# Keeping the second weight matrix in its own place: one load instead of two, and a new order of the whole program

## The chip, the cores and the metric

The kernel runs on one core of a Trainium2 chip. The metric is the device time of one execution in microseconds (us); lower is better. The engines are named as in the profile: PE (TensorE, its weight loads PEld), DVE (VectorE), ACT (ScalarE), POOL (GpSimd) and SP (SyncE), which issues the DMAs.

## The reference

The kernel is one block of a gated cross-attention model on 32 batches of 64 channels by 512 columns.

```
def attn(Q, K, V):                       # Q = layernorm(x), K = V = ctx
    q, k, v = Wq @ Q + bq, Wk @ K + bk, Wv @ V + bv     # 32, 32 and 64 channels
    att = softmax(einsum('bcn,bcm->bnm', q, k), axis=-1)  # 512 x 512 per batch
    return gamma * einsum('bcm,bnm->bcn', v, att) + V

def ffn(x):                              # x = layernorm(...), DIM 512, INTER 1792
    inter = x @ c1_w.T @ c2_w.T          # rank 16
    idx = argmax(inter in blocks of 32)  # 56 chosen rows for each token
    h = relu(einsum('bkm,bm->bk', w1[idx], x))
    return einsum('bk,bkm->bm', h, w2t[idx])

x = x + tanh(g_xattn[0]) * attn(layernorm(x), ctx, ctx)
x = x + tanh(g_ffn[0]) * ffn(layernorm(x))
```

The argmax has to come out as in full precision, so nearly every matmul is made from a high and a low half of its operands.

## The kernel before

**Tiling.** Two batches lie on the 128 partitions and make a pair; there are 16 pairs. Two pairs make a tile of 256 tokens for the feed-forward part; there are 8 tiles. The 1792 rows of w1 and of w2 (w2t) are 14 blocks of 128 rows, which the code numbers by `u`.

**A pair** goes through these steps, each a small function on one engine: `load` (SP), `stats` (DVE), `power` (POOL), `xn` and `xn_high` (ACT), `xn_low` (POOL), `ctx_high` (ACT) and `ctx_low` (POOL), `proj_q`, `proj_k`, `proj_v` (PE) and their halves (`q_high` on ACT, `q_low` on DVE and so on; `v_scale` finds the scale of v on DVE). Four times follow `energy` (PE, two matmuls into one of two PSUM banks, `ring`), `energy_max` (DVE), `energy_exp` (ACT, two activations), `p_high` (ACT), `p_low` (DVE), and `turn_high` and `turn_low`, DMAs of SP that transpose the two halves of the exponentials. The bodies of all four are indexed, so that `p_low` 1 3 is the last one of pair 1. `weigh_high` and `weigh_low` (PE) multiply by v, `normed` (DVE) divides by the row sums, `residual` (POOL) adds, `res_stats` (DVE) and `res_power` (POOL) make the second layernorm, `y` and `y_high` (ACT) and `y_low` (POOL) its halves, `turn_x2` (SP) transposes them. `rank` (PE) multiplies by c1, `rank_high` (ACT) and `rank_low` (DVE) split the result, and four times `mask` (PE) multiplies by c2 and `pick` (DVE, a reduction and a comparison, in that order) finds the largest of each 32. `turn_mask` (SP) transposes the mask.

**A tile** has 14 `up` blocks on PE (each a matmul that adds the mask, L1107, and twelve more of 256 columns), with `relu` (ACT) and `h_low` (DVE) for each two blocks, then for each pair 14 `down` blocks of three matmuls, `res_sum` and `store` (DVE) and `send` (SP). The first `up` of a tile waits for the masks of both its pairs.

**Weights.** w1 is scaled row by row: `w1_sum` (ACT), `w1_scale` (DVE), `w1_high` (ACT), `w1_low` (DVE or POOL), and `turn_w1` (SP) transposes both halves into `w1s`. w2 is scaled with one factor for the whole matrix, so its split has to wait for all its sums: `w2_sum` for 14 blocks (ACT), `w2_largest` (DVE, three small instructions), `w2_all` (POOL, a reduction over the partitions with `partition_all_reduce`), `w2_scale` (DVE), and then per block `w2_high` (ACT) and `w2_low` (seven blocks on DVE in one instruction, seven on POOL in two). The first `down` of tile 0 waits for all the low halves. Weight blocks come in through a staging tile `stage` of `SLOTS` = 6 blocks, by `load_weights`: numbers 0 to 13 are w1, 14 to 27 are w2 for the sums, and 28 to 41 are w2 again, for the split, because a staging block is overwritten after its sum. A load waits until the block six back has been used up (`wait_weights`).

**Order.** The order of the work is written out by hand. Tables give each step a number (`PAIR_TABLES`, `TILE_TABLES`, `WEIGHT_ITEMS`); `plan` shifts a pair's or tile's numbers by `PAIR_AT` or `TILE_AT` and sorts everything into one list. Every engine walks the same list (`walk`) and runs the steps that are its own, in that order, each after semaphore waits of its own. A waiting step holds up everything behind it on its engine.

```
def walk(steps):
    ...
    for _, name, *args in plan():
        if name in steps:
            steps[name](*args)
```

Of the kernel before, what the change touches and what calls it, by code (L numbers as in the profile page):

```python
# [44 lines left out]
PAIR_FIRST = [(-351.82, "power"), (-346.43, "ctx_high"), (-345.73, "stats"), (-338.18, "xn"),  # L45
              (-289.49, "stats_sum"), (-288.36, "ctx_low"), (-281.55, "proj_k"), (-237.64, "xn_high"),
              (-223.18, "z_ctx"), (-221.75, "xn_low"), (-194.81, "proj_q"), (-152.03, "q_high"),
              (-149.07, "k_high"), (-146.89, "q_low"), (-139.39, "k_low"), (-138.84, "proj_v"),
              (-119.13, "v_scale"), (-115.75, "z_add"), (-113.87, "energy", 0), (-100.75, "v_high"),
              (-96.96, "energy_max", 0), (-96.33, "v_low"), (-89.06, "energy_exp", 0), (-86.61, "energy", 1),  # L50
              (-85.02, "p_high", 0), (-77.56, "energy_max", 1), (-68.77, "energy", 2), (-66.08, "turn_v"),
              (-63.55, "p_low", 0), (-60.56, "energy_exp", 1), (-54.09, "turn_high", 0), (-50.91, "energy_max", 2),
              (-49.57, "p_high", 1), (-39.07, "turn_low", 0), (-38.16, "p_low", 1), (-26.5, "energy_exp", 2),
              (-22.55, "load"), (-14.76, "turn_low", 1), (-9.7, "energy", 3), (-7.95, "p_high", 2),
              (-6.31, "energy_max", 3), (-5.63, "energy_exp", 3), (-2.37, "turn_high", 1), (4.43, "recip"),
              (6.19, "p_high", 3), (8.24, "p_low", 2), (9.31, "turn_high", 2), (18.81, "recip_out"),
              (25.45, "turn_high", 3), (31.35, "weigh_high"), (32.41, "turn_low", 2), (34.56, "p_low", 3),
              (39.49, "recip_in"), (41.37, "turn_low", 3), (47.57, "weigh_low"), (63.64, "normed"),
              (72.46, "residual"), (73.28, "res_stats"), (73.33, "res_power"), (77.99, "y"), (78.07, "res_sum"),
              (78.11, "y_high"), (83.38, "y_low"), (87.37, "turn_x2"), (98.17, "rank"), (110.41, "rank_high"),  # L60
              (111.35, "rank_low"), (113.76, "mask", 0), (118.67, "pick", 0), (124.85, "mask", 1),
              (142.08, "pick", 1), (144.2, "mask", 2), (159.46, "pick", 2), (163.3, "mask", 3),
              (164.18, "pick", 3), (171.54, "turn_mask")]

PAIR_SECOND = [(-162.29, "stats"), (-162.12, "z_ctx"), (-159.21, "stats_sum"), (-150, "power"), (-92.22, "xn"),
               (-92.17, "ctx_high"), (-87.86, "xn_high"), (-86.9, "xn_low"), (-78.44, "proj_q"),
               (-72.58, "ctx_low"), (-70.57, "q_high"), (-69.92, "proj_k"), (-65.81, "z_add"), (-60.91, "q_low"),
               (-55.08, "proj_v"), (-47.4, "k_high"), (-43.45, "load"), (-38.42, "v_scale"), (-37.32, "k_low"),
               (-37.23, "v_high"), (-34.6, "energy", 0), (-33.49, "energy_max", 0), (-31.05, "energy_exp", 0),
               (-30.5, "v_low"), (-27.49, "p_high", 0), (-24.59, "energy", 1), (-24.37, "p_low", 0),  # L70
               (-24.07, "energy_max", 1), (-18.92, "turn_low", 0), (-17.73, "energy", 2),
               (-17.03, "energy_exp", 1), (-14.57, "energy_max", 2), (-11.91, "turn_high", 0),
               (-7.21, "energy_exp", 2), (-6.69, "p_high", 1), (-6.25, "energy", 3), (6.31, "turn_high", 1),
               (6.69, "p_high", 2), (6.8, "p_low", 1), (22.55, "energy_max", 3), (22.92, "turn_high", 2),
               (24.73, "energy_exp", 3), (25.52, "recip"), (33.83, "p_low", 2), (41.06, "turn_low", 1),
               (43.62, "recip_out"), (43.77, "turn_v"), (44.34, "p_high", 3), (45.07, "p_low", 3),
               (47.64, "turn_high", 3), (49.61, "turn_low", 2), (55.72, "turn_low", 3), (59.47, "weigh_high"),
               (60.84, "recip_in"), (63.81, "weigh_low"), (70.11, "normed"), (73.77, "residual"),
               (74.72, "res_stats"), (76.16, "res_sum"), (78.69, "res_power"), (79.11, "y_high"), (83.52, "y"),
               (85.8, "y_low"), (85.97, "turn_x2"), (90.85, "rank"), (91.1, "rank_high"), (94.3, "rank_low"),  # L80
               (95.05, "mask", 0), (97.21, "pick", 0), (97.6, "mask", 1), (98.02, "pick", 1), (98.17, "mask", 2),
               (102.6, "pick", 2), (107.7, "mask", 3), (108.62, "pick", 3), (111.48, "turn_mask")]

# [1099 lines left out]
```

## Time and profile before

| what | value |
|---|---|
| three runs | 558.83, 558.98, 562.45 us; median 558.98 us |
| the profiled execution | 560.13 us, span 558.0 us, mean granted PE clock 0.926 |
| PE busy | 474.6 us (85%), 3140 instructions |
| PEld busy | 297.5 us (53%) |
| DVE busy | 424.8 us (76%) |
| ACT busy | 336.4 us (60%) |
| POOL busy | 183.6 us (33%) |
| DMA queue q1 | 78.68 MB, 66.8% of 16 engines' span |

The span is the time between the first and the last recorded event of the profiled execution; the time beside it is that of the same execution as the device reports it. The shares of busy time are averages over a first stretch, in which the weights are prepared and the first pairs run, and the rest.

### The profile page before, as it was taken

The page shows a single profiled execution, that of the slowest core. Times are in us where ns is not written, and L with a number is a line of the kernel's source. Part 1 is how long each engine was busy: PE and PEld are TensorE (multiplying, and loading weights), DVE is VectorE, ACT ScalarE, POOL GpSimd, SP SyncE. Part 2 cuts the span into 40 slices and gives each one's busy share as a digit, 9 for nine tenths or more (in the row PEclk, how much of TensorE's full clock was granted, in tenths as well). Part 3 has the DMA queues.
Part 4 walks back from the last instruction along what each step waited for, and adds up shares of the span by engine and source line. Part 5 has one row for each costly group of instructions (what it writes and reads, how often), then busy time and mean ns, then how long its engine had stood idle before and what let it go on. Part 6 is the DMA issues. An engine that isn't in the chain of part 4 may idle for free.

```text
span 558.0 us, 9301 instructions
## 1 busy us (share of the span) xinstructions
PE 474.6 (85%) x3140; PEld 297.5 (53%) x3140; DVE 424.8 (76%) x647; ACT 336.4 (60%) x624; POOL 183.6 (33%) x179
## 2 busy tenths in 40 slices
PE   2305535189999999999999999999999999999997
...
GB/s 241 215 195 219 183 252 189 140 189 209 172 143 151 158 144 129 154 140 142 126 157 122 161 118 165 122 160 115 150 78 184 94 153 76 168 73 37 20 1 38
DMA packets 220095, 79.27 MB, mean 142 GB/s; under 512 B 205584, under 2 KB 206224, under 8 KB 220048
## 3 DMA queue, kind: packets, MB, share of 16 engines
q1 hardware_dynamic: 220048, 78.68, 66.8%
...
## 4 chain that ended last, share of the span: by engine, by line
PE 61%; DVE 10%; DMA 8%; issue 6%; SPq 6%; ACT 5%; POOL 3%; DVEq 0%; POOLq 0%; ACTq 0%
PE psF L1126 8%; PE psF L1128 7%; PE psF L1127 7%; PE psF L1110 7%; PE psF L1111 6%; PE psF L1112 6%; PE psA L1057 4%; SPq L483 4%; PE ring L1040 3%; PE ring L1008 3%; DMA pt<-ph 3%; PE psM L1092 2%; DMA w1s<-w 2%; PE psF L1107 2%; PE psA L1067 2%
## 5 line engine op out<-in xcount | busy, mean ns | idle before, releaser
L1110 PE MATMUL psF<-x,w1s 128*128 128x256 f16 x448 | 122.3, 273 | 0.0
L1111 PE MATMUL psF<-x,w1s 128*128 128x256 f16 x448 | 122.1, 273 | 0.0
L1112 PE MATMUL psF<-x,w1s 128*128 128x256 f16 x448 | 122.1, 273 | 0.0
L688 ACT ACTIVATE pe<-ring,nmax 128x512 f32<-128x512 f32 x128 | 86.1, 679 | 17.2 <-DVE nmax L867 17.2
L1126 PE MATMUL psF<-w2h,hh 128*128 128x512 f16 x224 | 85.6, 382 | 0.9 <-DVE hl L973 0.9
L877 DVE SCALAR_TENSOR_TENSOR ph<-pe,ph 128x1024 f16<-128x1024 f32 x64 | 81.9, 1280 | 5.5 <-ACT ph L699 3.2
L867 DVE TENSOR_REDUCE nmax<-ring 128x2 f32<-128x1024 f32 x64 | 78.0, 1219 | 9.9 <-PE ring L1040 9.4
L1127 PE MATMUL psF<-w2h,hl 128*128 128x512 f16 x224 | 84.9, 379 | 0.0
L1128 PE MATMUL psF<-w2l,hh 128*128 128x512 f16 x224 | 84.9, 379 | 0.0
L699 ACT ACTIVATE ph<-pe 128x1024 f16<-128x1024 f32 x64 | 67.3, 1052 | 1.6 <-DMA pt<-ph 0.7
L747 ACT ACTIVATE hh<-psF 128x512 f16<-128x512 f32 x56 | 33.0, 590 | 57.7 <-PE psF L1112 57.5
L1040 PE MATMUL ring<-ks,qs 128*128 128x512 f32 x128 | 49.9, 476 | 12.1 <-ACT pe L688 8.9
L973 DVE SCALAR_TENSOR_TENSOR hl<-psF,hh 128x512 f16<-128x512 f32 x56 | 38.3, 684 | 26.1 <-ACT hh L747 26.1
L559 POOL TENSOR_TENSOR xs<-xn,xs 128x512 fp32r<-128x512 f32 x16 | 20.4, 1274 | 95.9 <-ACT xs L655 95.8
L1110 PEld LDWEIGHTS psF<-x,w1s 128*128 128x128 f16 x448 | 43.9, 98 | 11.4 <-issue 5.5
L573 POOL TENSOR_TENSOR res<-att,res 128x512 f32<-128x512 f32 x16 | 20.6, 1288 | 88.2 <-DVE att L889 88.2
L927 DVE TENSOR_TENSOR eq<-psM,bmax 128x496 fp8e4<-128x496 f32 x64 | 39.2, 613 | 10.4 <-DVE bmax L920 3.4
L1111 PEld LDWEIGHTS psF<-x,w1s 128*128 128x128 f16 x448 | 43.9, 98 | 5.5
L1112 PEld LDWEIGHTS psF<-x,w1s 128*128 128x128 f16 x448 | 43.8, 98 | 5.0
L920 DVE TENSOR_REDUCE bmax<-psM 128x16 f32<-128x512 f32 x64 | 39.4, 615 | 7.9 <-PE psM L1092 7.4
L1092 PE MATMUL psM<-c2s,ts 128*128 128x512 f32 x64 | 32.9, 514 | 11.6 <-DVE eq L927 9.4
L1126 PEld LDWEIGHTS psF<-w2h,hh 128*128 128x128 f16 x224 | 21.8, 97 | 35.5 <-issue 17.2
...
## 6 DMA issues: line engine op xcount, KB each, us to landing
...
pt<-ph SPq DMA_TRANSPOSE x128, 3.2
...
```

The source lines that it names most:

```text
L688: act(pe[:, n % ESLOTS, k, :], bank(7 * p + 3 + i)[:, k, :], ACT.Exp, bias=nmax[:, n % 4, k:k + 1], accum_out=ssum[:, p % 4, col:col + 1]) ...
L699: act(ph[:, n % HSLOTS, 0, :, :], pe[:, n % ESLOTS, :, :], ACT.Copy, scale=PSC).then_inc(s_phi, 1)
L867: eng.tensor_reduce(nmax[:, n % 4, :], bank(7 * p + 3 + i)[:, :, :], AX_X, ALU.max, negate=True).then_inc(s_emax, 1)
L877: eng.scalar_tensor_tensor(out=ph[:, n % HSLOTS, 1, :, :], in0=pe[:, n % ESLOTS, :, :], scalar=PSC, in1=ph[:, n % HSLOTS, 0, :, :], op0=AL ...
L1040: last = mm(bank(r)[:, k, :], qs[:, p % 2, b, n:n + P], ks[:, p % 2, b, :], start=True, stop=True)
L1092: mm(psM[:, 0:hi - lo], ts[:, :], c2s[:, lo:hi], start=True, stop=True).then_inc(s_mps, 1)
L1110: mm(o, w1s[:, 0, c, cols], xh, start=False, stop=False)
L1111: mm(o, w1s[:, 1, c, cols], xh, start=False, stop=False)
L1112: last = mm(o, w1s[:, 0, c, cols], xl, start=False, stop=(c == NC - 1))
L1126: mm(o, hh[:, u, cols], w2h[:, u, :], start=(u == 0), stop=False)
L1127: mm(o, hl[:, u, cols], w2h[:, u, :], start=False, stop=False)
L1128: last = mm(o, hh[:, u, cols], w2l[:, u, :], start=False, stop=(u == NU - 1))
```

## The change

w2 is loaded once. Its 14 blocks come in as fp32 into a new tile `w2s`, of 16 places with the size of one high and one low half each; block u is put two places (`SPARE`) behind the place of its own halves, and `w2_raw` is the view of it as fp32. `w2_high` u writes the first half of place u, `w2_low` u the second. Since the fp32 of block u-2 lies in place u, `w2_high` u now waits for `w2_low` u-2. `load_weights` 14 to 27 wait for nothing, and each has a semaphore of its own (`s_w2in`); 28 to 41 are gone. Staging is for w1 alone and has 5 blocks. `c1_scale` gets a wait for the second group of small loads. All order tables are new: all their numbers differ, and so do the shifts. The lines of the tables tell a reader nothing; one of each kind stands in the diff.

```diff
-SLOTS = 6
+SLOTS = 5
+SPARE = 2
...
-PAIR_AT = [0.09, 76.36, 141.33, 205.59, 270.19, 334.27, 397.69, 462.17, 525.17, 590.32, 654.26, 719.12, 782.29,
+PAIR_AT = [-22.22, 88.28, 166.74, 247.87, 329.82, 409.64, 490.05, 571.68, 652.42, 734.19, 815.68, 897.45, 977.88,
...
-        w2h, w2l = sb("w2h", [P, NU, N], F16), sb("w2l", [P, NU, N], F16)
+        w2s = sb("w2s", [P, NU + SPARE, 2, N], F16)
...
+        s_w2in = [sem(f"w2in{u}") for u in range(NU)]
...
-        def wait_weights(eng, n):
-
-            u = n % NU
-            if n < NU:
-                w1_split(eng, u)
-            elif n < 2 * NU:
-                eng.wait_ge(s_w2mx, u + 1)
-            else:
-                eng.wait_ge(s_w2lp if u in POOL_LOW else s_w2lo, low_count(u))
+        def w2_raw(u):
+
+            return w2s[:, u + SPARE, :, :].rearrange("p h n -> p (h n)").bitcast(F32)
+
+        def w2_split(eng, u):
+
+            eng.wait_ge(s_w2lp if u in POOL_LOW else s_w2lo, low_count(u))
...
-            wloads = [(w1, u) for u in range(NU)] + [(w2, u) for u in range(NU)] * 2
-
             def load_weights(n):
-                if n < len(wloads):
-                    src, u = wloads[n]
+                u = n % NU
+                if n < NU:
                     if n >= SLOTS:
-                        wait_weights(eng, n - SLOTS)
-                    eng.dma_start(stage[:, n % SLOTS, :], src[u]).then_inc(s_w[n % SLOTS], 16)
+                        w1_split(eng, n - SLOTS)
+                    eng.dma_start(stage[:, n % SLOTS, :], w1[u]).then_inc(s_w[n % SLOTS], 16)
+                elif n < 2 * NU:
+                    eng.dma_start(w2_raw(u), w2[u]).then_inc(s_w2in[u], 16)
...
             def w2_low(u):
                 if u in POOL_LOW:
-                    sl, k = stage[:, (2 * NU + u) % SLOTS, :], low_count(u)
+                    sl, k = w2_raw(u), low_count(u)
                     eng.wait_ge(s_w2hi, u + 1)
                     eng.tensor_scalar(sl, sl, w2scale[:, u:u + 1], None, ALU.mult).then_inc(s_w2sc, 1)
                     eng.wait_ge(s_w2sc, k)
-                    eng.tensor_tensor(w2l[:, u, :], sl, w2h[:, u, :], ALU.subtract).then_inc(s_w2lp, 1)
+                    eng.tensor_tensor(w2s[:, u, 1, :], sl, w2s[:, u, 0, :], ALU.subtract).then_inc(s_w2lp, 1)
...
             def w2_sum(u):
-                n = NU + u
-                eng.wait_ge(s_w[n % SLOTS], 16 * (n // SLOTS + 1))
+                eng.wait_ge(s_w2in[u], 16)
                 eng.wait_ge(s_w1sum, NU)
                 wait(eng, s_w2mx, u)
-                act(junk[:, 0, :], stage[:, n % SLOTS, :], ACT.Abs, saturate=False, accum_out=w2max[:, u:u + 1]).then_inc(s_w2mx, 1)
+                act(junk[:, 0, :], w2_raw(u), ACT.Abs, saturate=False, accum_out=w2max[:, u:u + 1]).then_inc(s_w2mx, 1)
...
             def w2_high(u):
-                n = 2 * NU + u
-                eng.wait_ge(s_w[n % SLOTS], 16 * (n // SLOTS + 1))
+                eng.wait_ge(s_w2in[u], 16)
                 eng.wait_ge(s_gc, 7)
-                act(w2h[:, u, :], stage[:, n % SLOTS, :], ACT.Copy, scale=w2scale[:, u:u + 1]).then_inc(s_w2hi, 1)
+                if u >= SPARE:
+                    w2_split(eng, u - SPARE)
+                act(w2s[:, u, 0, :], w2_raw(u), ACT.Copy, scale=w2scale[:, u:u + 1]).then_inc(s_w2hi, 1)
...
             def c1_scale():
+                eng.wait_ge(s_more, 16 * NMORE)
...
                     eng.wait_ge(s_w2hi, u + 1)
-                    eng.scalar_tensor_tensor(out=w2l[:, u, :], in0=stage[:, (2 * NU + u) % SLOTS, :],
-                                             scalar=w2scale[:, u:u + 1], in1=w2h[:, u, :], op0=ALU.mult,
+                    eng.scalar_tensor_tensor(out=w2s[:, u, 1, :], in0=w2_raw(u),
+                                             scalar=w2scale[:, u:u + 1], in1=w2s[:, u, 0, :], op0=ALU.mult,
                                              op1=ALU.subtract).then_inc(s_w2lo, 1)
```

The matmuls of `down` read the two halves from `w2s` in the place of `w2h` and `w2l`; that is the rest of the diff.

Three places show how the tables move instructions. The lines of the changed kernel are one to three lower than those of the kernel before.

On POOL, behind the reduction of `w2_all` (L605, its two rows), before: `ctx_low` (L553), `residual` 1 (L573), the `power` of pair 3 (L543, L545), `res_power` 1 (L582, L584) and `y_low` 1 (L590).

```order
L605 ISA
L605 ISA gmax<-gmax 128x1
L553 ISA
L553 TENSOR_TENSOR cs<-ct,cs 128x512
L573 TENSOR_TENSOR res<-att,res 128x512
L543 TENSOR_TENSOR rstd<-rstd,half 128x1
L545 TENSOR_SCALAR rstd<-mv,rstd 128x1
L582 TENSOR_TENSOR rrstd<-rrstd,half 128x1
L584 TENSOR_SCALAR rrstd<-rmv,rrstd 128x1
L590 TENSOR_TENSOR yh<-y,yh 128x512
```

The same rows of the changed kernel, which end with the first `w2_low` of POOL (L610, L612).

```order
L603 ISA
L603 ISA gmax<-gmax 128x1
L571 ISA
L571 TENSOR_TENSOR res<-att,res 128x512
L551 TENSOR_TENSOR cs<-ct,cs 128x512
L580 TENSOR_TENSOR rrstd<-rrstd,half 128x1
L582 TENSOR_SCALAR rrstd<-rmv,rrstd 128x1
L588 TENSOR_TENSOR yh<-y,yh 128x512
L610 TENSOR_SCALAR w2s<-w2s,w2scale 128x512
L612 TENSOR_TENSOR w2s<-w2s 128x512
```

`residual` 1 has moved ahead of `ctx_low` 3, and the `power` of pair 3 is no longer between them and `res_power` 1.

On DVE, from `rank_low` 0 (L909) on, before: the first `pick` of pair 0 (L920, L927), `k_low` and `q_low` of pair 2 (L841, L834), `p_low` 1 3 (L877), `v_scale` 2 (L851 to L856) and the begin of `w2_largest` (L945, L947).

```order
L909 SCALAR_TENSOR_TENSOR ts<-psM,rinv,ts 128x128
L920 TENSOR_REDUCE bmax<-psM 128x16
L927 TENSOR_TENSOR eq<-psM,bmax 128x8x62
L841 SCALAR_TENSOR_TENSOR ks<-ring,bkc,ks 32x1024
L834 SCALAR_TENSOR_TENSOR qs<-ring,bqc,qs 32x1024
L877 SCALAR_TENSOR_TENSOR ph<-pe,ph 128x1024
L851 TENSOR_REDUCE vsc<-ring 128x1
L853 TENSOR_SCALAR vsc<-vsc 128x1
L855 RECIPROCAL vsc<-vsc 128x1
L856 TENSOR_TENSOR vsc<-vsc,gated 128x1
L945 TENSOR_SCALAR rinv<-rexp 128x14
L947 TENSOR_TENSOR w2q<-w2max,rinv 128x14
```

The same rows of the changed kernel, in which `p_low` is L876 and L882 is the reciprocal of pair 1's row sums.

```order
L840 SCALAR_TENSOR_TENSOR ks<-ring,bkc,ks 32x1024
L833 SCALAR_TENSOR_TENSOR qs<-ring,bqc,qs 32x1024
L919 TENSOR_REDUCE bmax<-psM 128x16
L926 TENSOR_TENSOR eq<-psM,bmax 128x8x62
L882 RECIPROCAL rec<-ssum 128x8
L919 TENSOR_REDUCE bmax<-psM 128x16
L926 TENSOR_TENSOR eq<-psM,bmax 128x8x62
L850 TENSOR_REDUCE vsc<-ring 128x1
L852 TENSOR_SCALAR vsc<-vsc 128x1
L854 RECIPROCAL vsc<-vsc 128x1
L855 TENSOR_TENSOR vsc<-vsc,gated 128x1
L876 SCALAR_TENSOR_TENSOR ph<-pe,ph 128x1024
```

`p_low` 1 3 now stands behind two picks of pair 0, the reciprocal and `v_scale` 2; `w2_largest` follows it.

On ACT, around `rank_high` 1 (L719 before, L717 after), with what each instruction waits for: `w2_high` (L743, L741), `p_high` (L699, L697), `energy_exp` (L688, L686) and `xn` and `xn_high` of pair 3 (L650, L655). Before:

```order
L743 ACTIVATE w2h<-stage,w2scale 128x512 [waits gchain,w0]
L699 ACTIVATE ph<-pe 128x1024 [waits pth10,exp]
L688 ACTIVATE pe,ssum<-ring,nmax 128x512 [waits plo,emax]
L688 ACTIVATE pe,ssum<-ring,nmax 128x512
L719 ACTIVATE ts<-psM,c1m 128x128 [waits mps,rps]
L743 ACTIVATE w2h<-stage,w2scale 128x512 [waits gchain,w1]
L650 ACTIVATE xn<-xt,rstd 128x512 [waits xlo,nmr]
L655 ACTIVATE xs<-xn 128x512 [waits qps,xn]
```

And of the changed kernel:

```order
L741 ACTIVATE w2s<-w2s,w2scale 128x512 [waits w2lo,gchain,w2in2]
L697 ACTIVATE ph<-pe 128x1024 [waits pth10,exp]
L686 ACTIVATE pe,ssum<-ring,nmax 128x512 [waits plo,emax]
L686 ACTIVATE pe,ssum<-ring,nmax 128x512
L741 ACTIVATE w2s<-w2s,w2scale 128x512 [waits w2lp,gchain,w2in3]
L717 ACTIVATE ts<-psM,c1m 128x128 [waits mps,rps]
L741 ACTIVATE w2s<-w2s,w2scale 128x512 [waits w2lo,gchain,w2in4]
L697 ACTIVATE ph<-pe 128x1024 [waits pth11,exp]
```

The waits for w0, w1 (the staged blocks) have become waits for w2in2 and so on and for the low halves, w2lo (of DVE) or w2lp (of POOL); `rank_high` 1 now stands behind such a wait of `w2_high` 3.

## Rows read from the trace of the kernel before

**Rows 1.** Page: busy tenths of PE in 40 slices of 13.95 us.

```profile
PE   2305535189999999999999999999999999999997
```

**Rows 2.** Timeline of PE: start, us, instruction, idle before and what ended it.

```profile
120.80 3.59 PE L1057 MATMUL psA<-pt,vt 128*64 128x512 f16 x16
...
126.45 0.28 PE L1107 MATMUL psF<-eqt,tieb 128*128 128x256 fp8e4 x1
```

**Rows 3.** Tile w2l: form x count: ns min/median/max, first and last start.

```profile
L1128 PE MATMUL psF<-w2l,hh x224: 379/379/379, 158.5 to 554.2; 128*128 128x512 f16 x112
L614 POOL TENSOR_TENSOR w2l<-stage,w2h x7: 1155/1160/1489, 109.6 to 154.3; 128x512 f16<-128x512 f32 x7
```

**Rows 4.** Windows, late stretch: length, busy us (instructions) of PE, PEld, DVE, ACT, POOL.

```profile
460.00:500.00 40.00, 37.95 (x294) 26.16 (x294) 27.77 (x43) 17.62 (x33) 8.62 (x9) 1.00 0.51 105
```

**Rows 5.** Timeline of POOL, around the all-reduce.

```profile
90.65 0.38 POOL L605 PARTITION_ALL_REDUCE gmax<-gmax  x1 [5.45 <-DVE gmax L949]
99.09 1.27 POOL L553 TENSOR_TENSOR cs<-ct,cs 128x512 fp32r<-128x512 f32 x1 [8.06 <-issue]
100.44 1.26 POOL L573 TENSOR_TENSOR res<-att,res 128x512 f32<-128x512 f32 x1
...
106.64 1.15 POOL L590 TENSOR_TENSOR yh<-y,yh 128x512 f16<-128x512 f32 x1 [1.69 <-ACT y L705]
```

**Rows 6.** Timeline of DVE, the same time.

```profile
83.33 0.68 DVE L927 TENSOR_TENSOR eq<-psM,bmax 128x496 fp8e4<-128x496 f32 x1
...
86.77 1.23 DVE L877 SCALAR_TENSOR_TENSOR ph<-pe,ph 128x1024 f16<-128x1024 f32 x1
...
90.20 0.17 DVE L949 TENSOR_REDUCE gmax<-w2q 128x1 f32<-128x14 f32 x1
...
94.97 1.14 DVE L889 SCALAR_TENSOR_TENSOR att<-psA,vsc,rows 128x512 f32<-128x512 f32 x1 [0.71 <-issue]
```

**Rows 7.** Waits of the DMA queue, 0 to 126 us: total, times, longest.

```profile
SPq L483 <- DVE ph L877: 10.7, 4, 4.9
...
SPq L449 <- DVE w L939: 0.9, 1, 0.9
```

**Rows 8.** Lines, 32 to 126 us: count | busy us, mean ns | idle.

```profile
L688 ACT ACTIVATE pe<-ring,nmax 128x512 f32<-128x512 f32 x20 | 13.5, 678 | 10.0 <-DVE nmax L867 10.0
...
L731 ACT ACTIVATE junk<-stage 128x512 fp8e4<-128x512 f32 x14 | 8.7, 619 | 0.3
...
L834 DVE SCALAR_TENSOR_TENSOR qs<-ring,bqc,qs 32x1024 fp32r<-32x1024 f32 x3 | 3.8, 1281 | 1.5 <-ACT qs L668 1.4
...
L559 POOL TENSOR_TENSOR xs<-xn,xs 128x512 fp32r<-128x512 f32 x3 | 3.8, 1272 | 2.3 <-ACT xs L655 2.2
...
L668 ACT ACTIVATE qs<-ring,bqc 128x1024 fp32r<-128x1024 f32 x3 | 3.3, 1108 | 1.2 <-PE ring L1008 1.2
```

**Rows 9.** Timeline of ACT, three places.

```profile
35.77 0.72 ACT L737 ACTIVATE w<-stage,rscale 128x512 f16<-128x512 f32 x1 [1.93 <-DMA w1s<-w]
...
47.40 1.05 ACT L699 ACTIVATE ph<-pe 128x1024 f16<-128x1024 f32 x1
...
72.97 0.80 ACT L712 ACTIVATE yh<-res,rrstd 128x512 f16<-128x512 f32 x1
```

**Rows 10.** Timeline of DVE at c2_low.

```profile
74.01 2.96 DVE L759 TENSOR_TENSOR c2s<-hl,c2s 128x1792 fp32r<-128x1792 f32 x1
```

**Rows 11.** Timeline of PE, 76 to 93 us.

```profile
79.17 0.31 PE L1081 MATMUL psM<-x,c1h 128*128 128x128 f16 x1
...
82.38 1.22 PE L1008 MATMUL ring<-xs,wqh 64*128 64x512 f32 x4
83.40 0.63 PE L1008 MATMUL ring<-xs,wql 64*128 64x512 f32 x2
86.77 0.76 PE L1027 MATMUL ring<-cs,wvh 128*128 128x512 f32 x1 [2.75 <-DVE qs L834]
...
89.04 0.63 PE L1092 MATMUL psM<-c2s,ts 128*128 128x512 f32 x1
```

More of the change, by code:

```diff
@@ L42 @@
 RES = 6
[L45 to L82, printed above, removed]
@@ L184 @@
-TILE_TABLES = [TILE_FIRST] + [TILE_ITEMS] * 6 + [TILE_LAST]
-TILE_AT = [212.28, 325.18, 452.54, 581.58, 709.62, 838.57, 969.54, 1730.58]
-WEIGHT_ITEMS = [(-452.51, "w1_sum", 0), (-301.73, "w1_sum", 1), (-233.13, "w1_scale", 0), (-233, "more_casts"),
[19 rows of a table removed]
-                (55.69, "load_weights", 16), (56.96, "load_weights", 17), (57, "w1_high", 13),
-                (57.38, "w2_sum", 2), (63.53, "w1_low", 13), (69.28, "load_weights", 18), (69.84, "w2_sum", 3),
-                (70.46, "load_weights", 19), (73.58, "load_weights", 20), (77.63, "w2_sum", 4),
[3 rows of a table removed]
-                (116.57, "load_weights", 25), (116.87, "load_weights", 26), (119.73, "load_weights", 27),
-                (120.39, "w2_sum", 10), (129.41, "w2_sum", 11), (132.03, "w2_sum", 12), (133.97, "w2_all"),
-                (135.85, "w2_sum", 13), (136.39, "w2_largest"), (137.95, "load_weights", 28),
-                (138.6, "load_weights", 29), (140.36, "load_weights", 30), (149.04, "w2_scale"),
[4 rows of a table removed]
-                (189.35, "load_weights", 35), (190.68, "w2_low", 2), (193.7, "load_weights", 36),
[5 rows of a table removed]
-                (237.14, "load_weights", 40), (237.66, "load_weights", 41), (240.48, "w2_high", 12),
-                (246.47, "w2_low", 12), (246.57, "w2_low", 11), (246.81, "turn_w1", 13), (252.09, "w2_high", 13),
-                (256.6, "w2_low", 13)]
```

185 lines of the change are left out of this document (112 added, 73 removed), and 113 rows, old and new, of tables (TILE_FIRST, TILE_ITEMS, TILE_LAST, WEIGHT_ITEMS).

## The prediction

> **What bounds the kernel now.** I read the page's slices first. TensorE (PE) is between 0 and 5 tenths busy for eight slices, some 112 us, 8 tenths in the ninth, and nearly full from there to the end [rows 1]. The timeline of PE shows the turn: `weigh_high` of pair 2 runs at 120.80, and at 126.45 the first matmul of tile 0's `up` starts (L1107) [rows 2]. After that PE goes on to 554.2, where its last matmul starts [rows 3], some 428 us with hardly a hole; the stretch with the widest ones, around the last pair, still has 37.95 of 40 us busy [rows 4]. So the time is the start of that `up`, plus PE's remaining work, which the change does not touch, plus the holes. Vector (DVE), Scalar (ACT), GpSimd (POOL) and the DMA queue (SP) matter only as far as they set the moment 126.45 or open new holes.
>
> What sets 126.45 is read backwards. Tile 0 needs the masks of pairs 0 and 1. Pair 1's `residual` waits on POOL: the all-reduce of `w2_all` starts at 90.65 and is recorded with 0.38, but POOL's next instruction starts 8.06 after its end, at 99.09; that one is `ctx_low` of pair 3 (1.27), and only then comes `residual` 1, 100.44 to 101.70, and later `y_low` 1, up to 107.79 [rows 5]. Its input was ready long before: `normed` 1 ran at 94.97 and took 1.14 [rows 6]. And `w2_all` waits for `w2_largest`, which ended on DVE at 90.37, shortly after `p_low` 1 3 (86.77 to 88.00) [rows 6].
>
> **The change part by part.**
>
> *Fourteen loads gone.* The second pass over w2 goes, some ten of its loads before 126.45 by my count along SP's order. On SP they would matter if SP were what others wait for. It is not: the loads' longest own wait is 0.9 us, while SP waits 10.7 us in all for DVE's `p_low` [rows 7]. I take 0, hidden behind SP's waits for the engines. If that cover were not there, ten issues would come back at about 0.5 each (estimate), 5 us: a rival. The Trainium skill ("Perfetto Trace Analysis", section What "DMA-bound" means) counts a kernel as DMA-bound when the issuing sequencer's track is solid with DMA slices; by that, fewer issues would be the gain. The waits just named speak against it here.
>
> *w2 kept as fp32.* `w2_sum`, `w2_high` and `w2_low` read and write the same shapes at another address: 0.
>
> *Five staging blocks, the wait in `c1_scale`.* w1's loads wait for the block five back. Behind it are SP's first transposes; it is part of the lead below. `more_casts`, earlier on DVE, already waits for the same semaphore: 0.
>
> *New waits.* `w2_high` u waits for `w2_low` u-2, and behind it on ACT stand, in the order shown, `rank_high` 1 and later `relu`. For `w2_high` 3 that is POOL's first low half, right behind `y_low` 1: two instructions, of which the second takes 1.16 [rows 3], in all some 3 us (estimate). `rank` 1 needs after the same `y_low` the transpose and its own matmuls; that path is longer now as well. I take 0; bounds 0 to 2 us.
>
> *The new order, first 50 us.* On ACT, 44 items of the table stand ahead of `p_high` 0 3 before and 34 after. Ten fewer: net four sums (0.62 each [rows 8]), three `w1_high` (0.72), a `q_high` (1.11) and two of 0.6 to 0.8 (estimate), together 7.1 us; `p_high` 0 3 ran at 47.40, for 1.05 [rows 9]. `normed` 0 also no longer queues behind a `p_low`, two `energy_max` and a `w1_low`; against that `c2_low` (2.96 [rows 10]) now stands between `normed` 0 and `res_stats` 0. I take the end of `rank` 0, now 79.17 + 0.31 = 79.48 [rows 11], to be 8 us earlier, 71.4; bounds 0 and 8 us.
>
> *From `rank` 0 to `p_low` 1 3.* Here the lead is spent. `p_low` 1 3 moves on DVE behind the first two `pick`s and `v_scale` 2. ACT's `y` pair ends at 73.77 now [rows 9], 5.7 before `rank` 0, so at 65.7 after. Then twelve ACT instructions stand before `xn_high` 2 is done: five sums (3.1), two `w1_high` (1.4), two `energy_exp` of two at 0.68 (2.7), a `p_high` (1.05), `xn` as `y` 0.80, `xn_high` as a sum 0.62: 9.7, up to 75.4. Then one after another: `xn_low` 1.27, `proj_q` 2 1.65 (82.38 to 84.03), `q_high` 1.11, `q_low` 1.28, then `proj_v` 2, `energy` 2 0 and `mask` 0 1 on PE 2.90 (86.77 to 89.67) [rows 8, 11], `pick` 0 1 1.5 (its second half is 0.68, the first alike), `v_scale` 1.1 (estimate: a reduce like that of a pick and three small ones) and `p_low` 1.23 [rows 6]: 12.1. With about 0.1 for each of seven hand-overs (estimate) `p_low` 1 3 ends at 88.2. It ends at 88.00 now: nothing is left of the lead.
>
> *From there to `up`.* `w2_largest` follows directly, 0.6, then 0.28 to the all-reduce: 89.1. POOL's next comes 8.44 later, as from 90.65 to 99.09 [rows 5]: 97.5. It is now `residual` 1, since `ctx_low` 3 stands behind it: 98.8 instead of 101.70, 2.9 us earlier. `normed` 1 must be done by 97.5; it follows `p_low` 1 3 by some 8 us, as now (88.00 to 96.11). `ctx_low` 3, 1.27, fits between `residual` and `res_power`, which waits for DVE's statistics meanwhile. From the end of `y_low` 1 to `up` it is 126.45 - 107.79 = 18.66, with the same rounds of `mask` and `pick`. So `up` starts 2.9 us earlier. `energy` 3 0, two matmuls, moves behind the first matmuls of `up` and gives back some 0.5 (estimate). Net -2.4. The bounds, by the lead: with 0 us of it `p_low` 1 3 ends 8 us later and the net is +5.6; if the hand-over in the middle does not cost it, the net is -7.5.
>
> The Trainium skill ("GPSIMD Engine Reference", section 2.1 Instruction dispatch) says that the first call of a freshly loaded POOL kernel pays about 6 us of code loading that no instruction shows. The hole here is 8.06 and stands behind the call. With 6 us in its place `residual` 1 would be bounded by `normed` 1, near 96.3, and the net would be about -3.6, 555.4 us.
>
> *The rest.* Between the masks and `up`, and round the `energy` banks, PE's order keeps the same distances to within 1 to 2 us in each tile, so I take the holes as they are.
>
> The profiled execution took 560.13 us with a span of 558.0, 2.1 around it; the median of the three runs is 558.98. The difference of -2.4 to -2.5 on the span is put on the median: 556.5.
>
> **The rivals.**
>
> 1. *The lead is lost early: slower.* The mechanism is the place of `p_low` 1 3. If `rank` 0 ends at 79.5 as now, the chain of 12 us behind it still stands, the largest and the all-reduce start 8 us later, and `up` at 126.45 - 2.9 + 8.1 = 131.7: 564.7 us. It turns slower from the point where `rank` 0 ends later than about 74. For it: at 35.77 ACT had waited 1.93 for a transpose of w1 [rows 9], and fewer staging blocks may add such waits. Against: the ten instructions are gone from ahead of `p_high` 0 3 whatever the waits.
>
> 2. *The lead survives.* If `xn` 2 or the picks come sooner than in my row, `up` starts up to 8 us earlier: 551.4. For it: the hand-overs are an estimate, and PE's three pieces need not follow each other as they do now. Against: the 9.7 on ACT is work without a gap.
>
> 3. *SP was the bound after all.* Ten issues less on the queue: 556.5 less 3 to 5, some 553. Against it the waits [rows 7].
>
> 4. *The holes close.* From 460 to 500 PE misses 2.05 us [rows 4], and I put about as much elsewhere (estimate). The new order puts `h_low` 6 5 ahead of `res_sum` 15. All holes closed: 552.5.
>
> 5. *The first `down` waits.* Its third matmul starts at 158.5, and the last low half on POOL started at 154.3 and took 1.16 [rows 3], 3 us before. Since `w2_high` u now waits for `w2_low` u-2, POOL's seven low halves and ACT's high halves form one chain. A slip by two links of some 3.8 each (estimate), less the 3 of slack, is 4.6: 561.
>
> **How the numbers follow.** The forecast (554 to 559.5 us) gets 0.50; rival 1 0.14, rival 2 0.08, rival 3 0.08, rival 4 0.12, rival 5 0.08. The time is the likeliest one's, 556.5. The range takes in rivals 3 to 5 and most of 2, and reaches to the edge of 1: 550 to 564.5. A measurement of this kernel can tell about 1% from no change, 5.6 us. Faster by more than that (below 553.4): all of rival 2, most of 3 and 4, a little of the forecast, 0.25. Slower by more (above 564.6): half of rival 1 and a little of 5, 0.10. Within: 0.65.
>
> **What would show it.** In the profile after: PE's first matmul of `up` near 124; `p_low` 1 3 on DVE near 88, behind two picks; the all-reduce near 89, and directly behind its hole `residual` 1, not `ctx_low`; `rank` 0 ended near 71. ACT's waits for w2's low halves in sum below 2 us. PE full from `up` to the end, with holes as now. I am wrong if `rank` 0 is not 8 us earlier, if `p_low` 1 3 is not the one that holds up the all-reduce, or if PE shows new holes in the tiles between, where DVE is nearly full and its order has changed everywhere.

## The result

The changed kernel takes 567.74 us (median of four runs, 566.65 to 568.30) where the kernel before takes 559.53 (four runs): a ratio of 1.014, 95% interval 1.0114 to 1.0165. It is slower by 8 us; the forecast was 556.5 with a range up to 564.5. The span of its profiled execution is 565.4 us, 7.4 more than before, and the same two parts that the prediction used tell where they are: `up` starts 5.97 us later, and PE's work from there to its last matmul takes 1.44 us more.

The busy slices of PE, of 14.1 us now (page of the changed kernel, to be read against [rows 1]): the first nine are at most 6 tenths full, where before the first eight were at most 5 and the ninth 8.

```profile
PE   2336155059999999999999999999999999999997
```

The timeline of PE shows `rank` 0's last matmul and the first of `up`; [rows 11] had the former at 79.17, [rows 2] the latter at 126.45.

```profile
73.25 0.31 PE L1080 MATMUL psM<-x,c1h 128*128 128x128 f16 x1
...
132.42 0.28 PE L1106 MATMUL psF<-eqt,tieb 128*128 128x256 fp8e4 x1
```

So the early lead is there: `rank` 0 ends 5.9 us earlier. It is lost, and as much again, before `up`. The timeline of DVE (to [rows 6]):

```profile
87.65 1.22 DVE L876 SCALAR_TENSOR_TENSOR ph<-pe,ph 128x1024 f16<-128x1024 f32 x1
88.78 1.12 DVE L944 TENSOR_SCALAR rinv<-rexp 128x14 int32<-128x14 int32 x1
...
90.15 0.17 DVE L948 TENSOR_REDUCE gmax<-w2q 128x1 f32<-128x14 f32 x1
...
98.11 1.11 DVE L888 SCALAR_TENSOR_TENSOR att<-psA,vsc,rows 128x512 f32<-128x512 f32 x1 [2.57 <-PE psA L1066]
```

`p_low` 1 3 (L876) ends at 88.87, 0.9 later than before (88.00) and 0.7 later than forecast (88.2), and the largest of w2 (L948) is ready at 90.32, where [rows 6] has 90.37. Up to here the lead is used up, and nothing more is lost. The timeline of POOL (to [rows 5]):

```profile
86.01 1.57 POOL L595 TENSOR_SCALAR stage<-stage,rscale 128x512 f32<-128x512 f32 x1 [8.09 <-ACT w L734]
87.67 2.21 POOL L597 TENSOR_TENSOR w<-stage,w 128x512 f16<-128x512 f32 x1
89.95 1.29 POOL L564 TENSOR_TENSOR res<-res,xt 128x512 f32<-128x512 f32 x1
98.30 0.38 POOL L603 PARTITION_ALL_REDUCE gmax<-gmax  x1 [7.06 <-issue]
105.82 1.25 POOL L571 TENSOR_TENSOR res<-att,res 128x512 f32<-128x512 f32 x1 [7.15 <-issue]
```

The all-reduce, which had started 0.28 behind the largest, starts 7.98 behind it. POOL has done `w1_low` 13 (L595, L597) and `z_add` 2 (L564) until 91.24, then it stands still for 7.06 us with nothing named as the cause ("issue"), runs the all-reduce, and stands still again for 7.15. The first pause was not to be seen before: there `z_add` 2 had ended at 85.20, and the 5.45 us up to the all-reduce in [rows 5] are put down to the largest, which came last. The row of `z_add` 2 in the timeline of POOL of the kernel before:

```profile
83.94 1.26 POOL L566 TENSOR_TENSOR res<-res,xt 128x512 f32<-128x512 f32 x1 [2.20 <-issue]
```

Why `z_add` 2 is late stands on ACT: the high half of w1's block 13, for which POOL's low half waits, ran at 63.40 in the kernel before and runs at 85.14 now (timelines of ACT, before and after).

```profile
63.40 0.70 ACT L737 ACTIVATE w<-stage,rscale 128x512 f16<-128x512 f32 x1
...
85.14 0.70 ACT L734 ACTIVATE w<-stage,rscale 128x512 f16<-128x512 f32 x1
```

Three smaller views. The tile w2s answers to [rows 3]; the third matmul of the first `down` starts at 163.1, and POOL's last low half starts at 158.1, so that the fifth rival did not happen.

```profile
L1127 PE MATMUL psF<-w2s,hh x224: 379/379/379, 163.1 to 561.6; 128*128 128x512 f16 x112
...
L612 POOL TENSOR_TENSOR w2s<-w2s x7: 1153/1157/2061, 115.2 to 158.1; 128x512 f16<-128x512 f32 x7
```

The window of [rows 4], now without a hole:

```profile
460.00:500.00 40.00, 40.00 (x290) 25.93 (x289) 33.57 (x47) 22.66 (x43) 5.79 (x6) 1.00 0.75 145
```

And the waits of ACT between 95 and 165 us for the low halves, which are new (us in total, times, longest):

```profile
ACT w2s L741 <- DVE w2s L966: 2.1, 2, 1.8
...
ACT w2s L741 <- POOL w2s L612: 1.3, 1, 1.3
```

They add up to 3.4 us where the prediction said below 2, but `rank_high` 1 behind them starts at 118.05, less than 0.3 us after the last matmul of `rank` 1 ends: little of it is on the path.

### The profile page after: what moved, and what is told of

It reads as the page before. It is cut to its first block, busy times and chain, and to the rows that moved or that the text cites. A ratio compares the mean times of both kernels' runs of the same rounds, so it can differ in the third digit from the quotient of the medians.

```text
span 565.4 us, 9285 instructions
## 1 busy us (share of the span) xinstructions
PE 478.5 (85%) x3140; PEld 296.2 (52%) x3140; DVE 427.5 (76%) x647; ACT 339.1 (60%) x624; POOL 190.4 (34%) x179
## 4 chain that ended last, share of the span: by engine, by line
PE 58%; DVE 6%; DMA 4%; issue 3%; POOL 2%; ACT 2%; SPq 1%; DVEq 0%; POOLq 0%; ACTq 0%
PE psF L1125 7%; PE psF L1127 7%; PE psF L1126 7%; PE psF L1109 6%; PE psF L1111 6%; PE psF L1110 6%; PE ring L1039 3%; PE psA L1056 3%; PE ring L1007 3%; DMA pt<-ph 2%; DVE ph L876 2%; PE psA L1066 2%; PE psM L1091 2%; PE psF L1106 2%; DVE bmax L919 1%
## 5 line engine op out<-in xcount | busy, mean ns | idle before, releaser
L876 DVE SCALAR_TENSOR_TENSOR ph<-pe,ph 128x1024 f16<-128x1024 f32 x64 | 86.5, 1351 | 9.2 <-DMA pt<-ph 6.3
L686 ACT ACTIVATE pe<-ring,nmax 128x512 f32<-128x512 f32 x128 | 86.0, 678 | 9.7 <-DVE nmax L866 9.4
L1125 PE MATMUL psF<-w2s,hh 128*128 128x512 f16 x224 | 85.4, 381 | 0.0
L1126 PE MATMUL psF<-w2s,hl 128*128 128x512 f16 x224 | 84.9, 379 | 0.0
L1127 PE MATMUL psF<-w2s,hh 128*128 128x512 f16 x224 | 84.9, 379 | 0.0
L697 ACT ACTIVATE ph<-pe 128x1024 f16<-128x1024 f32 x64 | 67.6, 1057 | 3.1 <-DMA pt<-ph 2.1
L571 POOL TENSOR_TENSOR res<-att,res 128x512 f32<-128x512 f32 x16 | 22.3, 1391 | 120.0 <-DVE att L888 112.9
L557 POOL TENSOR_TENSOR xs<-xn,xs 128x512 fp32r<-128x512 f32 x16 | 22.6, 1412 | 109.5 <-ACT xs L653 109.4
L1078 PE MATMUL psM<-x,c1h 128*128 128x128 f16 x64 | 12.6, 231 | 31.4 <-DMA x<-yh 31.4
L1125 PEld LDWEIGHTS psF<-w2s,hh 128*128 128x128 f16 x224 | 21.8, 97 | 31.6 <-issue 12.0
```

The source lines that it names most:

```text
L686: act(pe[:, n % ESLOTS, k, :], bank(7 * p + 3 + i)[:, k, :], ACT.Exp, bias=nmax[:, n % 4, k:k + 1], accum_out=ssum[:, p % 4, col:col + 1]) ...
L697: act(ph[:, n % HSLOTS, 0, :, :], pe[:, n % ESLOTS, :, :], ACT.Copy, scale=PSC).then_inc(s_phi, 1)
L876: eng.scalar_tensor_tensor(out=ph[:, n % HSLOTS, 1, :, :], in0=pe[:, n % ESLOTS, :, :], scalar=PSC, in1=ph[:, n % HSLOTS, 0, :, :], op0=AL ...
L1125: mm(o, hh[:, u, cols], w2s[:, u, 0, :], start=(u == 0), stop=False)
L1126: mm(o, hl[:, u, cols], w2s[:, u, 0, :], start=False, stop=False)
L1127: last = mm(o, hh[:, u, cols], w2s[:, u, 1, :], start=False, stop=(u == NU - 1))
```

## The experiments

Each was timed against the kernel before on the same chip; the median of the kernel before was 558.96, 558.67 and 558.45 us beside the three groups of runs. Theory A is that POOL pauses ahead of the all-reduce as well as behind it, and that the new order brought the first pause into the open by putting `z_add` 2 behind `w1_low` 13.

**1. `w1_low` 13 on DVE.** One entry of a list moves the low half of block 13 from POOL to DVE in the changed kernel; then nothing late stands ahead of `z_add` 2.

```diff
-        W1_POOL = (1, 3, 5, 7, 9, 11, 13)
+        W1_POOL = (1, 3, 5, 7, 9, 11)
```

> The changed kernel with the low half of w1's block 13 made on DVE (one instruction) in the place of POOL (two). Theory A, a pause of POOL ahead of the all-reduce: in the trace of after POOL stands still for 7.06 us between z_add 2 (ends 91.24) and the all-reduce (98.30), though the largest was ready at 90.32; z_add 2 stood behind that low half. Without it z_add 2 runs near 82.5 to 83.8, the pause of some 7 us ends near 91 beside POOL's wait for the largest, the all-reduce starts near 91.2, residual 1 near 99.5 (bounded by normed 1, which ends at 99.22), up near 126.5, and the time is 5 to 6.5 us lower than that of after: 561 to 563 us. Theory B, the pause is a wait for something later than z_add 2 (the largest, a load, the clock) and does not move with it: all-reduce near 98, 567 to 568 us. Theory C, what costs is the new waits of the high halves or holes of PE after up: no change either, and up stays near 132.

561.40 us (ten runs), ratio to before 1.0034 (1.0017 to 1.0051): some 6 us of the 8 are back. Its timeline of POOL:

```profile
83.13 1.28 POOL L564 TENSOR_TENSOR res<-res,xt 128x512 f32<-128x512 f32 x1 [4.64 <-issue]
90.82 0.38 POOL L603 PARTITION_ALL_REDUCE gmax<-gmax  x1 [6.41 <-DVE gmax L948]
100.14 1.26 POOL L571 TENSOR_TENSOR res<-att,res 128x512 f32<-128x512 f32 x1 [8.94 <-DVE att L888]
101.47 1.27 POOL L551 TENSOR_TENSOR cs<-ct,cs 128x512 fp32r<-128x512 f32 x1
```

`z_add` 2 (L564) ends at 84.41, the all-reduce starts 0.22 behind the largest (ready at 90.60), and the 6.41 us ahead of it are again put down to the largest. The 4.64 us of "issue" ahead of `z_add` 2 end with a step of ACT that it waits for and whose result it adds (L661, 82.20 to 83.00). `residual` 1 (L571) follows `normed` 1 (L888), which ends at 99.95. `up` starts at 126.81, 5.6 earlier than in the changed kernel. Theory A gave 126.5 and 561 to 563 us; theories B and C said 567.

**2. The pause laid open in the kernel before.** Nothing is moved; `z_add` 2 waits for the largest.

```diff
 def z_add(p):
     j, k = p % 2, p % RES
+    if p == 2:
+        eng.wait_ge(s_gc, 2)
```

> The kernel before with one wait added and nothing moved: z_add of pair 2 on POOL waits until the largest of w2 is there (near 90.4), so that it ends near 91.7 and not at 85.20. Theory A: the pause of POOL ahead of the all-reduce, hidden before in the 5.45 us that POOL waited for the largest, now stands in the open; the all-reduce starts near 98.8, ctx_low 3 near 106.5 to 107.3 and not 99.09, up 7 to 8 us later, 566 to 568 us: the whole loss of the change without any other part of it. Theory B or C: only the 1.3 us of z_add itself is added, 560 to 561 us.

566.58 us, ratio 1.0138 (1.0105 to 1.0170): this one wait makes a loss as large as that of the whole change. Its timeline of POOL:

```profile
90.45 1.26 POOL L568 TENSOR_TENSOR res<-res,xt 128x512 f32<-128x512 f32 x1 [8.76 <-DVE gmax L951]
97.83 0.38 POOL L607 PARTITION_ALL_REDUCE gmax<-gmax  x1 [6.12 <-issue]
105.61 1.25 POOL L553 TENSOR_TENSOR cs<-ct,cs 128x512 fp32r<-128x512 f32 x1 [7.41 <-issue]
```

After `z_add` 2 there are 6.12 us of "issue" ahead of the all-reduce and 7.41 behind it, and `up` starts at 132.89, 6.4 later than in [rows 2].

**3 and 4. No all-reduce.** DVE writes its column of maxima along 128 columns, PE transposes that, DVE reduces; POOL takes no part. In the changed kernel and in the kernel before:

```diff
-eng.partition_all_reduce(gmax[:, 1:2], gmax[:, 0:1], P, RMAX).then_inc(s_gall, 1)
...
+eng.tensor_scalar(gwide[:, :], idf[:, :], 0.0, gmax[:, 0:1], ALU.mult, ALU.add).then_inc(s_gwide, 1)
...
+eng.tensor_reduce(gmax[:, 1:2], psF[1][:, 0:P], AX_X, ALU.max).then_inc(s_gred, 1)
...
+eng.transpose(psF[1][:, 0:P], gwide[:, :], idf[:, :]).then_inc(s_gall, 1)
```

The line that goes was POOL's, the transpose is PE's, the other two are DVE's. In the kernel before, `w2_all`, now a step of PE, also gets another number in the order.

> The changed kernel with the largest over the partitions found without POOL: DVE spreads the 128 maxima along 128 columns, PE transposes them, DVE takes the maximum of each row. Theory A: both pauses of POOL (7.06 ahead of the all-reduce and 7.15 behind it) are gone, residual 1 starts right behind normed 1, near 99.4 and not 105.82, up near 126, 560 to 562 us. If pauses of POOL are not what held residual 1, it stays near 105 and the time at 567 to 568. A pause that stays without the all-reduce would show that it does not belong to that instruction.

563.07 us, ratio 1.0072 (1.0048 to 1.0097), 4.7 us less than the changed kernel and 1 more than theory A's range. Its timeline of POOL has no pause of "issue" left between `z_add` 2 and `residual` 1; POOL waits for `normed` 1 (L884):

```profile
89.37 1.28 POOL L566 TENSOR_TENSOR res<-res,xt 128x512 f32<-128x512 f32 x1
100.68 1.26 POOL L573 TENSOR_TENSOR res<-att,res 128x512 f32<-128x512 f32 x1 [10.03 <-DVE att L884]
```

From the end of `z_add` 2 to `residual` 1 there are 10.03 us where the changed kernel has 14.58, so the two pauses are not both there; that `normed` 1 hides neither of them is seen only in the next run. `residual` 1 starts 1.3 later than expected, since `normed` 1 is as much later, and that is about the size of the miss. `normed` 1 is the next bound here.

> The kernel before, with the largest over the partitions found by PE and DVE in the same way. Theory A: the 8.06 us behind the all-reduce are gone, ctx_low 3 runs near 90, residual 1 starts behind normed 1, near 96.3 to 97 and not 100.44, up 3.5 to 4.2 us earlier, 555 to 556 us. If the way from residual 1 to up is bounded elsewhere (the picks of pair 0, DVE being 76% busy), 558 to 560 us.

558.12 us, ratio 0.9984 (0.9957 to 1.0012): no difference that can be measured, a miss of the expected 555 to 556. The profiled execution of this kernel took 563.42 us, far from its median, so its times are not compared with those of other runs. One distance in its timeline of POOL settles what experiment 3 left:

```profile
85.66 1.26 POOL L570 TENSOR_TENSOR res<-res,xt 128x512 f32<-128x512 f32 x1 [2.21 <-issue]
91.02 1.27 POOL L557 TENSOR_TENSOR cs<-ct,cs 128x512 fp32r<-128x512 f32 x1 [4.10 <-ACT cs L642]
```

From `z_add` 2 to POOL's next instruction there are 4.10 us, less than either pause has taken in any run in which it lies open (6.12 and 6.93 at the least). So both pauses belong to the all-reduce. What holds `up` in the usual executions of this kernel stays open.

**5. One load in the old order.** The code of the change with the tables of before; the tables give way only where five blocks and the new waits force it.

```diff
+    moved = {("w2_low", 0): 160.3, ("w2_low", 1): 163.0, ("w2_low", 3): 172.0, ("w2_low", 2): 177.5, ("w2_high", 8): 206.0,
+             ("w2_low", 7): 216.0, ("load_weights", 9): -57.4, ("load_weights", 10): -41.4}
+    out = [(moved.get(tuple(item[1:]), item[0]), *item[1:]) for item in out]
...
+WEIGHT_ITEMS = [(-200.0, "load_weights", 5), ...
```

> The headline of the change without its new order: the kernel before with w2 loaded once and kept as fp32, the new waits and five staging blocks; its order tables stay but for what five blocks and the new waits force (load 5 and 9 of w1, the low halves 0, 2 and 7 of w2, high half 8, a few places each). Theory A, the loss is POOL's pause alone, which the new order lays open: z_add 2 still ends near 85 and the all-reduce starts near 90.6, so up starts between 125 and 128 and the time is that of before within 2 us, 557 to 561 us. Rival D, the second loads held up SP: 553 to 556 us. Rival C, the new waits between low and high halves, or five blocks, cost by themselves: up at 130 or later, 563 to 567 us.

565.48 us, ratio 1.0123 (1.0097 to 1.0150): theory A was wrong that nothing else here costs. The timeline of ACT shows where it begins, long before the pause; the first row is `w1_high` 6, the second `w1_high` 8, and [rows 9] had the first at 35.77 with 1.93 of waiting.

```profile
38.90 0.72 ACT L738 ACTIVATE w<-stage,rscale 128x512 f16<-128x512 f32 x1 [4.90 <-DMA w1s<-w]
...
45.65 0.72 ACT L738 ACTIVATE w<-stage,rscale 128x512 f16<-128x512 f32 x1 [2.52 <-DMA w1s<-w]
```

Both wait for a transpose of w1 on SP, which stands behind loads that now wait for a block one nearer. That is 4.6 us in all, and everything behind is as much later. From `z_add` 2 (89.82) to the largest (94.99) there are 5.17 us, as many as before (85.20 to 90.37), but the pause of POOL takes 7.21 in this run, and `up` starts at 132.74, 6.3 later than in [rows 2].

**6. The same with six blocks.** `SLOTS` is 6 again; the sixth staging block lies in a part of `hh` that is unused until the first `relu`.

```diff
-        stage = sb("stage", [P, SLOTS, N], F32)
+        stage = sb("stage", [P, SLOTS - 1, N], F32)
...
+        sixth = hh.ap().rearrange("p u k -> p (u k)")[:, NU * TOK - 2 * N:].bitcast(F32)
```

> As before_one_load, but with six staging blocks for w1: the sixth lies in a part of the tile hh that nothing uses before the first relu. In before_one_load the loads of w1 wait for a block one nearer; w1_high 6 stood at 38.89 in the place of 35.77 and w1_high 8 at 45.65 in the place of 41.05, and all behind them was 4.6 us late. If the fifth block was the whole of it, rank 0 is back near 79.5, up near 126.5 to 128 and the time is 558.5 to 561 us: then loading w2 once, with its new waits, costs and gives nothing. If the new waits or the fp32 place cost by themselves, 563 us or more. If the missing second loads give anything, 557 us or less.

558.88 us (twelve runs), ratio 1.0008 (0.9993 to 1.0023). Taken as a whole, loading w2 once and keeping it as fp32, with its new waits, costs nothing and gives nothing; in the old order the loss of experiment 5 was the sixth block that was missing, with what it set off behind it. The profiled execution took 561.17 us, and in it `rank` 0 ends at 81.37 and `up` starts at 129.64, both later than expected, while PE takes 425.63 us from there to its last matmul, 2.1 less than before. So it is the sum that comes out even; what each part is worth by itself this run doesn't show.

**7. Six blocks in the new order.** The same block in the changed kernel; load 5 goes into the first group.

> The changed kernel with six staging blocks (the sixth in the same part of hh), its load 5 of w1 in the first group. If the new order has made room for five blocks, rank 0 stays near 73 and the time at 566 to 568 us, since z_add 2 stands behind the low half of block 13 all the same and the pause of POOL is not moved. If five blocks delay block 13 as well, its high half comes earlier than 85.14, z_add 2 with it, and the time falls by as much, up to 5 us.

566.21 us, ratio 1.0150 (1.0128 to 1.0173), against 1.014 of the changed kernel. The new order has made room for five blocks. In its timeline of POOL the all-reduce and `residual` 1 start as in the changed kernel:

```profile
98.10 0.38 POOL L609 PARTITION_ALL_REDUCE gmax<-gmax  x1 [7.33 <-issue]
105.59 1.25 POOL L577 TENSOR_TENSOR res<-att,res 128x512 f32<-128x512 f32 x1 [7.12 <-issue]
```

**8. The second loads put back.** Fourteen loads more on SP, into staging blocks that nothing reads; their work is extra.

```diff
+                else:
+                    w1_split(eng, NU - 1)
+                    w1_split(eng, NU - 2)
...
+                    eng.dma_start(stage[:, n % SLOTS, :], w2[u]).then_inc(s_again[n % SLOTS], 16)
```

> The changed kernel with fourteen loads of w2 put back on SP, into staging blocks that nothing reads any more, at places like those of the second pass in the kernel before: twelve ahead of up, two behind it. They are extra work. If issues on SP are worth what rival 3 of the prediction took, up moves 3 to 5 us and the time goes to 571 to 573 us. If SP has the time, as the prediction took it, 567 to 569 us.

566.10 us, ratio 1.0138 (1.0108 to 1.0168): they cost nothing. The time is 0.9 below the lower of the two expected ranges. SP has the time; between a load that starts at 101.76 and the next transpose it waits 6.9 us (timeline of SP).

```profile
101.76 0.53 SPq L454 DMA_DIRECT2D stage<-in_w  x1
109.16 1.24 SPq L488 DMA_TRANSPOSE pt<-ph  x1
```

**9 and 10. The next bound, and the repairs together.** As experiment 1, and on PE `energy` 2 1 goes behind `weigh_low` 1.

```diff
+    moved = {("energy", 2, 1): 169.0}
+    out = [(moved.get(tuple(item[1:]), item[0]), *item[1:]) for item in out]
```

> As w1_low13_on_dve, and on PE weigh_high 1 and weigh_low 1 stand ahead of energy 2 1, as in the kernel before. In w1_low13_on_dve residual 1 starts at 100.13, right behind normed 1 (ends 99.95), which waits for weigh_low 1; weigh_high 1 starts at 93.88 behind energy 2 1. If that order is what holds normed 1, weigh_high 1 starts 1 to 1.5 us earlier, the pause of POOL behind the all-reduce (to about 98.7 to 99.3) becomes the bound, and up is 0.8 to 1.4 us earlier: 560 to 560.6 us. If weigh_high 1 waits for its transposed input instead, no change: 561.4 us.

559.19 us (ten runs), ratio 1.0007 (0.9978 to 1.0036): the same as the kernel before, and a little below the expected 560 to 560.6. In the timeline of PE `weigh_high` 1 (L1058) starts at 88.67 where it had started at 93.88, and waits now for its transposed input; the last row is the first matmul of `up`.

```profile
88.67 3.40 PE L1058 MATMUL psA<-pt,vt 128*64 128x512 f16 x16 [2.24 <-DMA pt<-ph]
93.40 1.05 PE L1068 MATMUL psA<-pt,vt 128*64 128x512 f16 x8 [1.33 <-DMA pt<-ph]
...
124.17 0.28 PE L1108 MATMUL psF<-eqt,tieb 128*128 128x256 fp8e4 x1
```

`up` starts 2.6 us earlier than in experiment 1, but `rank` 0 already ends 1.6 earlier (72.43 for 74.06), ahead of the step that was moved; the move itself is worth about 1 us. `up` starts 2.3 us earlier than in [rows 2], and still the time is not lower: PE's last matmul starts at 553.75, 0.5 before the 554.2 of [rows 3]. The rest of PE's work is 1.8 us longer in the new order.

> w1_low13_weigh_first with six staging blocks: the three repairs together. Against w1_low13_weigh_first (up at 124.16, 559.19 us) no change if five blocks cost the new order nothing: 558 to 560 us. If they cost it something before rank 0, up to 3 us less, 556 to 558 us, which would be faster than the kernel before.

560.30 us, ratio 1.0037 (1.0021 to 1.0053): 0.3 above the expected 558 to 560; a sixth block adds nothing here either. No version in this study beats the kernel before by more than the noise.

**11. `residual` 1 ahead of `ctx_low` 3.** Experiment 5 with this one move.

> As before_one_load, with residual 1 ahead of ctx_low 3 on POOL, the one move of the new order that the prediction counted as a gain. residual 1 then starts where ctx_low 3 does, 1.35 us earlier, near 99.1; if it lies on the way to up, up and the end are 1.3 us earlier than in before_one_load. If another path (ctx_low 3 to pair 3, or the masks of pair 0) bounds up, no difference from before_one_load.

566.19 us, ratio 1.0139 (1.0109 to 1.0169), no better than experiment 5. The profiled execution took 568.60 us and was late from `rank` 0 on, so only distances within its timeline of POOL are read; they show why a gain is not to be expected in the old order:

```profile
107.53 1.25 POOL L575 TENSOR_TENSOR res<-att,res 128x512 f32<-128x512 f32 x1 [7.74 <-issue]
108.85 1.27 POOL L555 TENSOR_TENSOR cs<-ct,cs 128x512 fp32r<-128x512 f32 x1
110.20 1.50 POOL L545 TENSOR_TENSOR rstd<-rstd,half 128x1 f32<-128x1 f32 x1
...
112.15 0.56 POOL L584 TENSOR_TENSOR rrstd<-rrstd,half 128x1 f32<-128x1 f32 x1
```

`residual` 1 (L575) starts first, but `ctx_low` 3 (L555) and `power` 3 (L545) now stand between it and `res_power` 1 (L584), which comes 4.6 us behind the start of `residual` 1; in the changed kernel, where `power` 3 is further back, it comes 2.7 behind (105.82 to 108.52).

## Why the prediction was wrong

The mechanism that the prediction followed was the right chain, and one link of it was missing. Its steps against the profile after, in us:

| step | forecast | measured |
|---|---|---|
| `rank` 0 ends | 71.4 | 73.56 |
| `p_low` 1 3 ends | 88.2 | 88.87 |
| largest of w2 ready | 88.8 | 90.32 |
| all-reduce starts | 89.1 | 98.30 |
| `residual` 1 starts | 97.5 | 105.82 |
| `up` starts (126.45 - 2.9) | 123.55 | 132.42 |
| PE from `up` on, against before | +0.5 | +1.44 |

**The step that failed** is "0.28 to the all-reduce" in the part From there to `up`. It took the distance between the largest and the all-reduce in [rows 5] as a price, and looked only at what stands behind the all-reduce on POOL. In that row POOL had been idle for 5.45 us, and the idle time was put down to the largest, which came last; experiments 1 and 2 show that a pause of POOL was in it, hidden as long as `z_add` 2 ends early enough. The prediction did not ask what now stands ahead of the all-reduce on POOL: `w1_low` 13, behind a high half that ACT makes 21.7 us later (63.40 to 85.14), and `z_add` 2. That is 7.70 of the 9.81 us between the forecast of -2.4 and the measured +7.41 on PE's end. Of the others, `p_low` 1 3 has 0.67, the largest 0.85 (its first instruction, at 88.78, took 1.12), the pause behind the all-reduce -0.92 (7.52 from start to start in the place of 8.44), the way from `residual` 1 to `up` 0.59 (26.60 for 26.01), and PE's rest 0.94.

The Trainium skill ("GPSIMD Engine Reference", section 2.1 Instruction dispatch) puts the code loading of some 6 us, which no instruction shows, at the first call of a freshly loaded kernel, and the trace agrees with the length and the place: 6.12 to 7.33 us ahead of the all-reduce in the kernels in which the pause lies open. The prediction had weighed this rule against the pause behind the call, which is a second one: 6.93 to 8.06 us in the kernels where nothing else ends it. That either pause is a load of code no run shows; the two queues that carry instructions moved 0.41 and 0.18 MB in the changed kernel and the same without the all-reduce (experiment 3).

**Point by point.** Fourteen loads at 0: right (experiment 8, and experiment 6 for the sum). fp32 and new waits at 0: right as a sum with the loads (experiment 6), though ACT's waits were longer than said. Five blocks as a part of the lead: right for the new order (experiment 7); the prediction saw the danger (its first rival, the wait at 35.77) and experiment 5 shows that it costs 4.6 us before `rank` 0 where the order does not give way. The lead of 8 us: 5.9 measured, and spent on the way as it was worked out. `residual` 1 ahead of `ctx_low` 3: it does run first, behind a pause that starts 7.6 us later. First rival: the sign came out, and some 6 of the 8 us (564.7), but by another mechanism, since `rank` 0 was early and `p_low` 1 3 on time. Second, third and fifth rival: refuted. Fourth: the window of [rows 4] did close, but PE's rest as a whole grew.

**What stays open.** Of the 1.44 us by which PE's rest is longer, `energy` 3 0 behind the first `up` is a part, as forecast (0.55 in the trace, from its start at 133.12 to the next matmul at 133.67); the other 0.9 was not tried. Why the kernel before without its all-reduce is not faster is open too. And the pause ahead of the all-reduce is not of one length: in [rows 5] it fitted into 5.45 us, in experiment 6 into 5.79, and elsewhere it took up to 7.33.
